# The last group of a streamed transformer layer: two stages by token halves, finer waits, rows stored in pieces

### What is the reference?

```python
x = x + attn_like(layernorm(x))       # below
x = x + ffn(layernorm(x))
# attn_like(x): 32 x 2048 tokens of width 1024
xn = layernorm(x); gate, gg = split(xn @ gate_w); gate, gg = silu(gate), silu(gg)
u, Bm = (xn * gate) @ state_w, gg @ state_w
delta = softplus(mean(xn @ state_w)); y = scan(exp(-delta), delta * Bm * u)
x = x + y @ out_w
return x + gelu(layernorm(x) @ mlp_w1) @ mlp_w2      # 1024 -> 4096 -> 1024
# ffn(x): int8-like weights scaled by 1/127, 1024 -> 3072 -> 1024
return (silu(x @ wg.T) * (x @ wu.T)) @ wd.T
```

### What does the change do?

For the last group alone, except that the finer waits on hidden chunks hold in every group:

- M2's second column half runs over all pairs for `tau` 0 and 1, and then again for `tau` 2 and 3. Statistics, root, apply and transposes follow for each half of the tokens by itself; the applied rows go to `HA` in place of `HB`.
- F's first 8 pairs run for tokens 0 to 255, then again for tokens 256 to 511 (256 matmuls with 256 moving columns in place of 128 with 512); the other 16 pairs run as before. ScalarE and VectorE evict those in halves.
- M2 and FD wait, pair by pair, for the four hidden chunks that the pair needs, in place of all chunks ahead of the first matmul.
- The last group's rows are stored as one DMA for the first 512 columns of all tiles, and one for each tile's other 512 columns, each as soon as its part is final.

```diff
-            store_y(NG - 1)
+            xl = X[LAST % 3][:, :].rearrange("p (t d) -> p t d", t=NT)
+            sy.wait_ge(v_fd, 8 * LAST + 4)
+            sy.dma_start(out=y_out[LAST, :, :, 0:512], in_=xl[:, :, 0:512]).then_inc(d_yl[NT], 16)
+            for tau in range(NT):
+                sy.wait_ge(v_fd, 8 * LAST + 4 + tau + 1)
+                sy.dma_start(out=y_out[LAST, :, tau, 512:D], in_=xl[:, tau, 512:D]).then_inc(d_yl[tau], 16)
...
-            def tm_half(name, g, h, n_pairs, done, used, bank_wait):
+            def tm_half(name, g, h, n_pairs, done, used, bank_wait, hid_wait, tps=(0, 1)):
                 for jj in range(n_pairs):
                     w = pair(name, g, n_pairs * h + jj)
-                    for tp in range(2):
+                    hid_wait(4 * jj + 4)
+                    for tp in tps:
...
-                t.wait_ge(a_m1, 32 * g + 32)
+                def hid_wait(k):
+                    t.wait_ge(a_m1, 32 * g + k)
+
                 for h in range(2):
-                    for jj in tm_half("M2", g, h, 8, p_m2, p_m2w, bank_wait):
+                    if g == LAST and h == 1:
+                        for tp in range(2):
+                            for _ in tm_half("M2", g, h, 8, p_m2, p_m2w, bank_wait, hid_wait, (tp,)):
+                                pass
+                        return
...
+            def half_group(bank, w, c0, half, signal):
+                for k in range(KD):
+                    ins = t.matmul(ps[bank][:, 0:GH], w[:, c0 + k * P:c0 + (k + 1) * P],
+                                   BT[:, k * G + GH * half:k * G + GH * (half + 1)], start=(k == 0), stop=(k == KD - 1))
+                ins.then_inc(signal, 1)
+
+            def last_ffn_up():
+                def bank_wait(i):
+                    if i >= 8:
+                        t.wait_ge((a_fg, v_h)[i % 2], 24 * LAST + (i - 8) // 2 + 1)
+                    else:
+                        t.wait_ge(v_m2, 8 * LAST + i + 1)
+
+                for half in range(2):
+                    t.wait_ge(d_zl[half], 32)
+                    for m in range(NHALF):
+                        w = pair("F", LAST, m)
+                        for i in (2 * m + 2 * NHALF * half, 2 * m + 1 + 2 * NHALF * half):
+                            bank_wait(i)
+                            half_group(i % 8, w, 1024 * (i % 2), half, p_f)
+                for m in range(NHALF, KF):
...
-                t.wait_ge(v_h, 24 * g + 24)
+                def hid_wait(k):
+                    t.wait_ge(v_h, 24 * g + k + (NHALF if g == LAST else 0))
...
+            def last_ln3_apply():
+                for half in range(2):
+                    ac.wait_ge(v_ln3, LAST + half + 1)
+                    for tau in (2 * half, 2 * half + 1):
+                        ac.activation(HA[:, tau * D:(tau + 1) * D], X[LAST % 3][:, tau * D:(tau + 1) * D], AF.Identity,
+                                      scale=R3[:, tau:tau + 1], bias=NB3[:, tau:tau + 1]).then_inc(a_z, 1)
+                        transpose_z(LAST, tau)
+
+            def last_ffn_gate():
+
+                for q in range(KF + NHALF):
+                    ac.wait_ge(p_f, 48 * LAST + 2 * q + 1)
+                    ac.wait_ge(v_h, 24 * LAST + max(q - 2, 0))
+                    n = GH if q < 2 * NHALF else G
+                    ac.activation(FS[q % 3][:, 0:n], ps[2 * q % 8][:, 0:n], AF.Silu, scale=QS).then_inc(a_fg, 1)
...
+            def last_mlp2_ln3():
...
+                dv.wait_ge(v_xz, 4 * LAST + 4)
+                columns(0, range(NT))
+                for half in range(2):
+                    columns(1, (2 * half, 2 * half + 1))
+                    for tau in (2 * half, 2 * half + 1):
+                        ins = dv.bn_aggr(AG3[:, 2 * tau:2 * tau + 2], BN3[:, tau * 12:tau * 12 + 12])
+                    seq(ins)
+                    r = R3[:, 2 * half:2 * half + 2]
+                    seq(dv.tensor_scalar(VE[:, 0:2], AG3[:, 4 * half + 1:4 * half + 4:2], EPS, None, ALU.add))
+                    rsqrt(r, VE[:, 0:2], 2)
+                    dv.scalar_tensor_tensor(NB3[:, 2 * half:2 * half + 2], AG3[:, 4 * half:4 * half + 4:2], -1.0, r,
+                                            ALU.mult, ALU.mult).then_inc(v_ln3, 1)
+
+            def last_hidden():
+                for q in range(KF + NHALF):
+                    dv.wait_ge(p_f, 48 * LAST + 2 * q + 2)
+                    dv.wait_ge(a_fg, 24 * LAST + q + 1)
...
```

More of the change, by code:

```diff
@@ L31 @@
 NPE = 5
+LAST = NG - 1
+NHALF = 8
+GH = G // 2
 NS = 11
@@ L188, in build_program @@
         d_sw = [sem(f"d_sw{i}") for i in range(4)]
+        d_zl = [sem(f"d_zl{i}") for i in range(2)]
+        d_yl = [sem(f"d_yl{i}") for i in range(NT + 1)]
         d_ca, d_id, d_sb, d_cb = sem("d_ca"), sem("d_id"), sem("d_sb"), sem("d_cb")
@@ L203, in consumed @@
             if name == "F":
-                return p_f, 48 * g + 2 * j + 2
+                return p_f, 48 * g + 2 * j + 2 + (2 * NHALF if g == LAST else 0)
             half = NPAIR[name] // 2
@@ L278, in _ @@
                     load_x(g + 2)
-            store_y(NG - 1)
+            xl = X[LAST % 3][:, :].rearrange("p (t d) -> p t d", t=NT)
[4 more added lines that the diff above has]
+                sy.dma_start(out=y_out[LAST, :, tau, 512:D], in_=xl[:, tau, 512:D]).then_inc(d_yl[tau], 16)
             for i in range(3):
-                sy.wait_ge(d_y[i], 16 * len(range(i, NG, 3)))
+                sy.wait_ge(d_y[i], 16 * len(range(i, NG - 1, 3)))
+            for i in range(NT + 1):
+                sy.wait_ge(d_yl[i], 16)
         @block.gpsimd
@@ L446, in tm_half @@
                                     ins.then_inc(done, 1)
-                    if jj < n_pairs - 1:
+                    if jj < n_pairs - 1 and tps[-1] == 1:
                         ins.then_inc(used, 1)
@@ L458, in bank_wait @@
                         t.wait_ge(a_m1, 32 * g + last_on_bank(32, i) + 1)
-                t.wait_ge(a_m1, 32 * g + 32)
+                def hid_wait(k):
+                    t.wait_ge(a_m1, 32 * g + k)
                 for h in range(2):
-                    for jj in tm_half("M2", g, h, 8, p_m2, p_m2w, bank_wait):
+                    if g == LAST and h == 1:
[3 more added lines that the diff above has]
+                        return
+                    for jj in tm_half("M2", g, h, 8, p_m2, p_m2w, bank_wait, hid_wait):
                         if 0 < g < NG - 1 and h == 0 and jj == 0:
@@ L465, in mlp2 @@
                             delta(g + 1, XT)
+            def half_group(bank, w, c0, half, signal):
[17 more added lines that the diff above has]
+                for m in range(NHALF, KF):
+                    w = pair("F", LAST, m)
+                    for i in (2 * m + 2 * NHALF, 2 * m + 1 + 2 * NHALF):
+                        bank_wait(i)
+                        fm_group(i % 8, w, 1024 * (i % 2), BT, p_f)
             def ffn_up(g):
@@ L473, in ffn_up @@
                             t.wait_ge((a_fg, v_h)[i % 2], 24 * g + m - 3)
-                        elif g + 1 < NG:
+                        else:
                             li = last_on_bank(16, i)
                             t.wait_ge((v_bm, v_u)[li % 2], 8 * (g + 1) + li // 2 + 1)
-                        else:
-                            t.wait_ge(v_m2, 8 * g + last_on_bank(8, i) + 1)
                         fm_group(i % 8, w, 1024 * (i % 2), BT, p_f)
@@ L485, in bank_wait @@
                     else:
-                        li = last_on_bank(48, i)
+                        li = last_on_bank(48 + 2 * NHALF, i)
                         t.wait_ge((a_fg, v_h)[li % 2], 24 * g + li // 2 + 1)
-                t.wait_ge(v_h, 24 * g + 24)
+                def hid_wait(k):
+                    t.wait_ge(v_h, 24 * g + k + (NHALF if g == LAST else 0))
                 for h in range(2):
-                    for jj in tm_half("FD", g, h, 6, p_fd, p_fdw, bank_wait):
+                    for jj in tm_half("FD", g, h, 6, p_fd, p_fdw, bank_wait, hid_wait):
                         if g + 1 < NPE and h == 1 and jj == 3:
@@ L513, in _ @@
                     state(g + 1)
-                ffn_up(g)
-                if g + 1 < NG:
+                    ffn_up(g)
                     out_proj(g + 1)
+                else:
+                    last_ffn_up()
                 ffn_down(g)
@@ L587, in transpose_z @@
                 ac.dma_start_transpose(BT3[:, :, tau * P:(tau + 1) * P],
-                                       HB[:, tau * D:(tau + 1) * D]).then_inc(d_zT, 16)
+                                       (HB if g < LAST else HA)[:, tau * D:(tau + 1) * D]
+                                       ).then_inc(d_zT if g < LAST else d_zl[tau // 2], 16)
+            def last_ln3_apply():
[11 more added lines that the diff above has]
+                    ac.activation(FS[q % 3][:, 0:n], ps[2 * q % 8][:, 0:n], AF.Silu, scale=QS).then_inc(a_fg, 1)
             def evict_mlp1(g):
@@ L645, in _ @@
                     decay(g + 1)
-                ln3_apply(g)
```

(35 more changed lines are left out.)

### What does the profiler show before the change?

How to read it: one execution, slowest core, us unless ns; L and a number is a source line. 1 busy time by engine, 2 the same in 40 slices (tenths; PEclk the granted TensorE clock), 3 DMA queues, 4 the chain that set the end, 5 groups by cost and what they waited for, 6 DMA issues and landing times.

```text
span 5001.2 us, 62773 instructions; the slowest of 8 cores (4983.5 to 5001.2 us)
## 1 busy us (share of the span) xinstructions
PE 4922.8 (98%) x22976; PEld 2237.6 (45%) x22976; DVE 1820.4 (36%) x2906; ACT 1085.3 (22%) x1646; POOL 125.5 (3%) x241
## 2 busy tenths in 40 slices
PE   6999999999999999999999999999999999999989
PEld 3444444444444444444444444444444444444434
DVE  6243341433414344143441524424144342433311
ACT  3222213222122211222112131121312203222111
POOL 0111110000000000000000000000000000000000
PEclk9999999999999999999999999999999999999999
DMA  9999999989764846648465574755757566574653
GB/s 244 177 143 189 165 172 226 182 223 211 194 192 135 213 141 151 193 132 211 143 176 174 144 204 143 183 162 155 199 144 186 160 160 194 144 186 143 160 153 117
DMA packets 373496, 865.63 MB, mean 173 GB/s; under 512 B 184528, under 2 KB 184656, under 8 KB 368848
## 3 DMA queue, kind: packets, MB, share of 16 engines
q1 hardware_dynamic: 178560, 697.48, 46.0%
q0 software_dynamic: 34128, 124.27, 16.1%
q10 hardware_dynamic: 160512, 39.87, 6.8%
HBM read 868.32 MB, written 77.59 MB: 189 GB/s over the span
## 4 chain that ended last, share of the span: by engine, by line
PE 95%; DMA 3%; ACTq 1%; DVE 1%; issue 1%; ACT 0%; SPq 0%; DVEq 0%; POOL 0%; POOLq 0%
PE ps L303 61%; PE ps L443 29%; PE ps L406 4%; DMA BT<-HID 1%; DMA W<-s_G 1%; DMA X<-x_in 1%; ACTq L582 0%; ACTq L587 0%; PE ps L314 0%; DMA W<-w_G 0%; DVE BN L678 0%; DVE TMP L696 0%; DVE HID L702 0%; ACT BT L570 0%; ACT HID L608 0%
## 5 line engine op out<-in xcount | busy, mean ns | idle before, releaser
L303 PE MATMUL ps<-BT,W 128*128 128x512 bf16 x10240 | 2220.9, 380 | 27.3 <-DMA BT<-HID 25.3
L443 PE MATMUL ps<-W,HID 128*128 128x512 bf16 x7168 | 1555.3, 379 | 3.6 <-ACT HID L598 2.3
L303 PEld LDWEIGHTS ps<-BT,W 128*128 128x128 bf16 x10240 | 1002.8, 98 | 1239.5 <-issue 35.9
L443 PEld LDWEIGHTS ps<-W,HID 128*128 128x128 bf16 x7168 | 701.1, 98 | 849.0 <-issue 5.2
L832 DVE SCALAR_TENSOR_TENSOR HID<-ps,FS 128x512 bf16<-128x512 f32 x384 | 264.0, 691 | 871.4 <-PE ps L303 831.6
L303 PE MATMUL ps<-GTGG,W 128*128 128x512 bf16 x2048 | 446.9, 380 | 7.4 <-DVE TMP L759 3.1
L598 ACT ACTIVATE HID<-ps,CBM 128x512 bf16<-128x512 f32 x512 | 345.2, 690 | 492.7 <-PE ps L303 460.5
L619 ACT ACTIVATE FS<-ps 128x512 f32<-128x512 f32 x384 | 227.6, 598 | 975.7 <-PE ps L303 975.5
L303 PE MATMUL ps<-XT,W 128*128 128x512 bf16 x1920 | 419.6, 381 | 1.4 <-ACT XT L525 1.4
L819 DVE TENSOR_TENSOR X<-X,ps 128x512 f32<-128x512 f32 x128 | 82.3, 684 | 768.9 <-PE ps L443 768.9
L303 PEld LDWEIGHTS ps<-GTGG,W 128*128 128x128 bf16 x2048 | 200.4, 98 | 250.7 <-issue 10.9
(11 more groups left out here) (76 smaller groups left out, 1551.0 us busy)
## 6 DMA issues: line engine op xcount, KB each, us to landing
W<-s_M SPq DMA_DIRECT2D x407, 512.0 KB, 4.0
W<-s_F SPq DMA_DIRECT2D x304, 512.0 KB, 3.5
W<-s_FD SPq DMA_DIRECT2D x152, 512.0 KB, 3.9
W<-s_G SPq DMA_DIRECT2D x120, 512.0 KB, 5.6
W<-w_M POOLq DMA_DIRECT2D x105, 512.0 KB, 13.5
W<-w_F POOLq DMA_DIRECT2D x80, 512.0 KB, 7.5
y_out<-X SPq DMA_DIRECT2D x16, 2048.0 KB, 12.6
W<-s_S SPq DMA_DIRECT2D x60, 512.0 KB, 4.0
```

The costliest lines, as they stand in the source:

```text
L303: ins = t.matmul(ps[bank][:, :], w[:, c0 + k * P:c0 + (k + 1) * P], rhs[:, k * G:(k + 1) * G], start=(k == 0), stop=(k == KD - 1))
L443: ins = t.matmul(ps[i % 8][:, :], HID[:, k * G + tau * P:k * G + (tau + 1) * P], w[:, 512 * kk:512 * (kk + 1)], start=(k == 0), stop=(k == ...
```

### What were the times without the change?

| | us |
|---|---|
| times of the kernel before (2 executions) | 5001.09, 5250.74 |
| the profiled execution | 5002.71 |
| its span, slowest core (core 5) | 5001.2 |
| TensorE busy | 4922.8 (98%) |
| VectorE busy | 1820.4 (36%) |
| ScalarE busy | 1085.3 (22%) |
| share of TensorE in the chain that ended last | 95% |

### Faster or slower?

About level: a run takes 0.29% less time than it did.

The kernel got a little faster: the ratio of the times after to the times before is 0.9971, 95% interval 0.9963 to 0.9978. On the median of 4996.68 us before (40 executions) that is 14.5 us less, between 11.0 and 18.5, and far inside 2%. In many executions of either kernel the cores of one die run at a lower clock, which is why the plain median of the changed kernel reads 5101.19 us; the ratio rests on the executions without that, of which those of the changed kernel lie mostly between 4978 and 4984 us.

What follows compares the result with a forecast made beforehand. TensorE was taken to bound the last group. Terms of 16.6 + 2.7 + 1.1 + 1.3 + 1.1 + 3 = 25.8 us removed, 8 left or added, gave 18 us less: 5001 to 4983 us, range 4968 to 5003.

Steps and rivals of the forecast that it cites:

- The finer waits: Waits ahead of MLP-down, FFN-down and in group 0: removing them saves 1.14, 1.31 and an estimated 1.1 us.
- The last store: End of kernel: the last store shrinks from 2048 KB in 6.3 us to 256 KB near 3.2 us, 3 us less.
- The narrow matmuls: Last group's FFN-up: 256 matmuls of 256 columns might cost as much as with 512, adding 27.5 us, time 5011 us.
- The halves: Between MLP-down and FFN-up, last group: token halves hide most of TensorE's 16.58 us wait, not all.
- the first half's chain: From the first half's last MLP-down matmul to FFN-up: about 15 us against 13.8 us of cover, leaving 1.5 us.
- The second stand: FFN-up after eight banks, 7 us of work: ScalarE and VectorE, busy with the second half, cost 5 us more waiting.
- The clock: Behind the 16.58 us wait, 1.2 GHz costs 2.7 us, removed; a shorter dip and narrow matmuls add 1 to 2.
- the long wait: TensorE's largest stand, 16.58 us between MLP-down and FFN-up of the last group, which ended with the transposes.

### Why was the prediction right, and in which step it was not?

The forecast was 4983 us, within 2%, range 4968 to 5003. The executions of the changed kernel that the ratio rests on lie at 4978 to 4991 us, inside that range, and the direction was right: 14.5 us faster by the ratio, 11.0 to 18.5 by its interval, where 18 were forecast. That the time itself agrees to about a microsecond is luck: the forecast counted from the 5001 us of one trace, where the kernel before lies at about 4997 us in the median, and this offsets most of what it promised too much.

**The main cause of the outcome.** TensorE sets the end, so the change is worth what it takes from TensorE's idle time in the last group and from the last store. Summed over stages, in the mean of eight cores: 4.2 us by the smaller last store, 5.9 us between MLP-down and FFN-down (1.2 of which are the finer wait ahead of FFN-down), 1.2 us ahead of MLP-down, 1.1 us in group 0. The halves gave little because the first half's transposes now run beside weight refills at twice the old pace: TensorE's wait for them fell from 16.6 to only 11.4 us. With the refills held back until these transposes had landed, the stretch went from 96.9 to 92.1 us; with the refills forced under the transposes in the kernel before, it went from 102.8 to 113.3 us.

**The finer waits, 1.14 and 1.31 us, and 1.1 us in group 0.** The forecast removed three waits of TensorE by letting MLP-down and FFN-down wait pair by pair. Right: none of the three is left in the trace.

**The last store, forecast 3 us.** Right in kind, too small: from FFN-down's start to the last instruction it takes 45.4 us in place of 49.7, which is 4.2 us unrounded. The forecast took the 3.2 us of a transpose as the floor of a small transfer; a store of 256 KB landed in 2.1 us.

**The narrow matmuls.** The danger named was that 256 matmuls of 256 columns cost as much as with 512. They took 0.109 us each at full clock, half of the 0.216 of 512 columns but for 1.2 ns each, 0.3 us in all.

**The halves, 8 us left of the idle time: the step that failed.** The forecast had the token halves hide all but 8 us of what TensorE loses between MLP-down and FFN-down, 1.5 of them in a wait for the first half's transposes. Of 102.8 us between MLP-down and FFN-down 82.8 are matmuls (384 at 0.2157 us, the rate that 256 of them show in 55.2 us), so 20 us could be won; 14.1 stayed (96.9 - 82.8) where the forecast left 8, and 11.4 of them are that wait. The sum took the first half's chain over from the trace before, 8.8 us from its first apply to TensorE's start, with transposes of 3.2 us. Those had run when the ring of weight buffers was full and no refill was under way. In the changed kernel the first half's slower transpose took 10.6 to 18.0 us, depending on the core. What the forecast did not ask is which transfers the new order of the matmuls sets off: the second pass of MLP-down's second half frees eight buffers of 512 KB in 13.8 us, 4.2 MB, which alone would need 304 GB/s, twice the 152 GB/s of the stage before the change. With the refills held back the first half's transposes landed in 3.0 to 5.8 us and 9.3 us were left (92.1 - 82.8), so 4.8 of the 6.1 us by which the step missed are this collision. The trace of the kernel before could have warned: over its 16 groups the same transposes took 3.1 to 10.7 us on one core, and one of them with a single refill beside it took 6.3 us in place of 3.2.

**The second stand, forecast 5 us.** After 64 narrow matmuls TensorE has filled its eight banks and must wait until ScalarE, busy with the second half's applies and transposes, empties one. This stand was not to be seen in the changed kernel, for TensorE stood in front of FFN-up while ScalarE did that work. With the refills held back it came out at 5.6 to 7.5 us, and with the clock's dip behind it 9.3 us were left of the 20, near the forecast's 8: its sum holds for a kernel without the collision, though with its 1.5 us for the transposes gone and the second stand longer.

**The clock.** The forecast charged 2.7 us behind the long wait and 1 to 2 us for a shorter dip and the narrow matmuls. In the changed kernel the granted clock falls to 0.50 (1.2 GHz) during the wait as before, and 0.50 stands from 4848 to 4853 us on its slowest core; the 256 narrow matmuls took 29.5 to 31.0 us on the eight cores where 0.109 each gives 27.9. From FFN-up's start to FFN-down's start the eight cores lost 2.3 us in the mean against 0.109 and 0.216 us a matmul, and 2.0 before (the wait ahead of FFN-down taken off); with the 0.3 us of the narrow matmuls that is 2.6 where the forecast had 1 to 2. A wait made shorter by a third gave nothing of the dip back.

One bound holds for all this: the measured ratio allows 11.0 to 18.5 us, so the stage sums, from one profiled execution of each kernel, agree with it but are not proved to the microsecond. The finer waits and stores alone measured 0.9996, interval 0.9980 to 1.0012, and the changed kernel with held refills 0.9969, interval 0.9956 to 0.9983; these times do not resolve the single parts, so the sizes of the parts rest on the stretches in the traces. The forecast's 18 us lie just inside the interval as well: the whole time alone would not have shown the step that failed.

### What carries over to other kernels?

When a loop order is changed, list anew when each buffer becomes free: a pass that frees nothing, followed by one that frees everything, doubles the pace of the refills (here 8 issued in 12.41 us where the kernel before issued 11 in 34.85). A transfer on the critical path keeps its old duration only if the same traffic runs beside it, so price it from a stretch with the traffic to come or hold the other transfers back by a wait on it; here such a wait in the DMA queue shortened the stretch by 4.8 us and brought no wait for weights later. And look at what each engine is doing in the gap before hiding it: once TensorE no longer stood for the transposes, it stood 5.6 to 7.5 us for ScalarE's applies, transposes and table load. Read the durations of a kind of transfer over the whole trace and not in the studied group alone.

### What did the runs show of the hardware?

- A DMA transpose of a 128x1024 tile, 3.1 to 3.4 us with no other transfer under way, took up to 18.0 us beside refills of 512 KB, and the refills grew from 3.6 to 11.8 us. The transposes' packets hold about 250 bytes each (0.92 MB in 3684), those of the refills about 3.6 KB (3.21 MB in 885). Together they moved 158 to 174 GB/s on core 1 from 4832 to 4847 us with a DMA share of 1.11 to 1.17, and 260 GB/s at 1.13 on core 0 from 4832 to 4838 us, where refills alone gave 317 GB/s at 0.90 once they were held back. The Trainium skill's page "DMA: Bandwidth & Descriptors", section "Issuing engines are not separate DMA queues", states that DMAs of all issuing engines run on the same 16 DMA engines and interleave; the trace agrees, as the two queues took 63.0% and 48.8% of the same 16 engines' time in one stretch. The Trainium skill, same page, section "Queues, rings and completion order", states that each engine takes turns between queues packet by packet. That would fit small packets waiting behind large ones; no run here shows the order of the packets.
- The cores of one execution differ widely in this: the wait for the transposes was 7.47 us on core 0 and 14.88 us on core 1. Why stays open. Whether transfers of other cores slow these down as well was not tried; with the refills held back, and with them forced under the transposes, all eight cores changed together, and each core's times count from its own first instruction, so the traces of two cores cannot be laid side by side.
- Beside refills the instruction that issues a transpose takes longer as well: up to 9.51 us of ScalarE's queue for one, against 1.23 to 1.29 us in the last group of the kernel before, and ScalarE's next activation stood 8.39 us behind it.
